# Two transformer layers on one core: the prologue of the routed attention in another order

### What does this kernel compute?

```python
def _L1_xattn_ref(x, cond, q_w, q_b, kv_w, kv_b, proj_w, proj_b):
    B, N, C = x.shape
    condN = cond.shape[1]
    H = NUM_HEADS
    hd = C // H
    scale = hd ** (-0.5)
    q = (x @ q_w + q_b).reshape(B, N, H, hd).transpose(0, 2, 1, 3)
    kv = (cond @ kv_w + kv_b).reshape(B, condN, 2, H, hd)
    k = kv[:, :, 0].transpose(0, 2, 1, 3)
    v = kv[:, :, 1].transpose(0, 2, 1, 3)
    attn = jnp.einsum('bhnd,bhmd->bhnm', q * scale, k)
    attn = jax.nn.softmax(attn, axis=-1)
    out = jnp.einsum('bhnm,bhmd->bhnd', attn, v)
    out = out.transpose(0, 2, 1, 3).reshape(B, N, C)
    return out @ proj_w + proj_b
...
x = x + _L0_xattn_ref(_layernorm(x, axis=-1), ctx_768, ...)
x = x + _L0_ffn_ref(_layernorm(x, axis=-1), ...)
x = x + _L1_xattn_ref(_layernorm(x, axis=-1), ctx_768, ...)
x = x + _L1_ffn_ref(_layernorm(x, axis=-1), ...)
return x
```

### Which lines change?

On VectorE, `key_lo` of both batches, the copy of the value bias and the addition to `obias` now stand before `combine(0)` and `statistics(0)`, which stood first. On TensorE, the keys and values of both batches stand before the product with the value bias, which stood between batch 0 and batch 1. The instructions are the same; the order in two streams is another.

```diff
--- before.py
+++ after.py
@@ -1202,14 +1202,13 @@
             pe.wait_ge(weights_in, WEIGHTS)
             pe.wait_ge(ones_set, 6 + CHUNKS)
             pe.wait_ge(packed, 8)
-            keys(0)
-            values(0)
+            for b in range(2):
+                keys(b)
+                values(b)
             pe.wait_ge(vb_set, 1)
             for k in range(KD):
                 ins = pe.matmul(o_ps[0][:, 0:D], vb_wide[:, k, :], wo_sb[:, k, :], start=(k == 0), stop=(k == KD - 1))
             ins.then_inc(vb_turned, 1)
-            keys(1)
-            values(1)
             pe.wait_ge(obias_ready, 1)
             for p in PERIODS:
                 for i in range(PAIRS):
@@ -1319,15 +1318,15 @@
                 dve.memset(v_sb[i][:], 1.0).then_inc(ones_set, 1)
             for c in range(CHUNKS):
                 dve.memset(nm[c][:], 0.0).then_inc(ones_set, 1)
+            dve.wait_ge(ones_set, 6 + CHUNKS)
+            dve.wait_ge(biases_in, BIASES)
+            for b in range(2):
+                key_lo(b)
+            dve.tensor_copy(vb_wide[:], vb_sb[:].unsqueeze(2).to_broadcast([P, KD, P])).then_inc(vb_set, 1)
+            dve.wait_ge(vb_turned, 1)
+            dve.tensor_tensor(obias[:], obias[:], o_ps[0][:, 0:D], ALU.add).then_inc(obias_ready, 1)
             combine(0)
             statistics(0)
-            dve.wait_ge(ones_set, 6 + CHUNKS)
-            dve.wait_ge(biases_in, BIASES)
-            dve.tensor_copy(vb_wide[:], vb_sb[:].unsqueeze(2).to_broadcast([P, KD, P])).then_inc(vb_set, 1)
-            key_lo(0)
-            dve.wait_ge(vb_turned, 1)
-            dve.tensor_tensor(obias[:], obias[:], o_ps[0][:, 0:D], ALU.add).then_inc(obias_ready, 1)
-            key_lo(1)
             for p in PERIODS:
                 for i in range(PAIRS):
                     if is_batch(p + 1):
```

### Where does the old version spend its time?

How to read it: one execution, slowest core, us unless ns; L and a number is a source line. 1 busy time by engine, 2 the same in 40 slices (tenths; PEclk the granted TensorE clock), 3 DMA queues, 4 the chain that set the end, 5 groups by cost and what they waited for, 6 DMA issues and landing times. The chain is left out here.

```text
span 1709.0 us, 24802 instructions
## 1 busy us (share of the span) xinstructions
PE 1405.6 (82%) x7660; PEld 1079.4 (63%) x7661; DVE 810.5 (47%) x1632; ACT 578.9 (34%) x1244; POOL 565.2 (33%) x746
## 2 busy tenths in 40 slices
PE   6999999150899999999359999267778699999988
PEld 4666666150788888888235565155556577778777
DVE  3555665461233333332465664365654366666621
ACT  2333333010222223222124555134345455555400
POOL 3111210337055555400444352333441434334300
PEclk9999999555899999999559999678889899999999
DMA  2000100614133332100736642311210123223235
GB/s 80 18 18 17 34 7 7 238 68 160 34 102 101 101 101 99 54 25 25 169 63 107 93 74 40 124 32 31 63 46 31 62 88 112 80 84 115 74 105 160
DMA packets 93746, 129.92 MB, mean 76 GB/s; under 512 B 9202, under 2 KB 72114, under 8 KB 91634
## 3 DMA queue, kind: packets, MB, share of 16 engines
q1 hardware_dynamic: 85842, 95.49, 20.8%
q0 software_dynamic: 7552, 33.56, 6.0%
q10 hardware_dynamic: 288, 0.07, 0.0%
HBM read 87.15 MB, written 29.10 MB: 68 GB/s over the span
## 5 line engine op out<-in xcount | busy, mean ns | idle before, releaser
L1930 DVE TENSOR_TENSOR l0f_prod<-l0f_silu,l0f_u 128x512 f32<-128x512 f32 x78 | 53.7, 688 | 258.0 <-ACT l0f_silu L1649 254.7
L2511 POOL TENSOR_TENSOR l1fe_w_lo<-l1f_stage,l1fe_w_hi 128x768 fp32r<-128x768 f32 x64 | 119.0, 1862 | 171.5 <-ACT l1fe_w_hi L2531 171.5
L1649 ACT ACTIVATE l0f_silu<-l0f_g 128x512 f32<-128x512 f32 x78 | 46.7, 599 | 229.6 <-PE l0f_u L1674 229.6
L2646 DVE TENSOR_TENSOR l1fe_h_lo<-l1fe_prod,l1fe_h_hi 128x512 fp32r<-128x512 f32 x64 | 89.2, 1394 | 50.4 <-ACT l1fe_h_hi L2549 50.4
L60 POOL TENSOR_TENSOR l_nwt<-l_rstd 128x2 f32<-128x2 f32 x48 | 9.3, 194 | 284.3 <-DVE l_rstd L92 281.8
L434 ACT ACTIVATE l_prob<-l_score,l_nmax 128x256 f32<-128x256 f32 x128 | 59.4, 469 | 124.0 <-DVE l_nmax L629 73.6
L1288 DVE TENSOR_REDUCE l_nm<-l_s 128x4 f32<-128x1024 f32 x64 | 78.0, 1219 | 40.9 <-PE l_s L1170 40.9
L1582 POOL TENSOR_TENSOR l0f_w_lo<-l0f_stage,l0f_w_hi 128x2048 fp32r<-128x2048 f32 x21 | 96.4, 4592 | 1.7
L1672 PE MATMUL l0f_yp<-l0f_w_hi,l0f_ht_hi 128*128 x312 | 94.3, 302 | 0.2 <-ACT l0f_y L1643 0.2
L2566 PE MATMUL l1fe_y<-l1fe_w_hi,l1fe_h_hi 128*128 128x256 f32 x256 | 77.1, 301 | 17.2 <-DVE l1fe_h_lo L2646 15.9
L1674 PE MATMUL l0f_yp<-l0f_w_lo,l0f_ht_hi 128*128 x312 | 88.0, 282 | 0.0
(11 more groups left out here) (311 smaller groups left out, 3972.7 us busy)
## 6 DMA issues: line engine op xcount, KB each, us to landing
l0f_stage<-in_L_ffn_w_gate_up POOLq DMA_DIRECT2D x16, 1024.0 KB, 5.1
l0f_stage<-in_L_ffn_w_down POOLq DMA_DIRECT2D x8, 1024.0 KB, 6.3
l1f_stage<-in_L_ffn_Wg SPq DMA_DIRECT2D x16, 512.0 KB, 4.8
l1f_stage<-in_L_ffn_Wu SPq DMA_DIRECT2D x16, 512.0 KB, 5.8
l1f_stage<-in_L_ffn_Wd SPq DMA_DIRECT2D x16, 512.0 KB, 6.8
l1f_comb<-l1fd_combt SPq DMA_DIRECT2D x8, 1024.0 KB, 4.9
l0f_sorted_x<-l0f_zeros SPq DMA_DIRECT2D x1, 4992.0 KB, 19.2
l0f_rows<-l0f_sorted_x SPq DMA_DIRECT2D x39, 128.0 KB, 2.1
```

The lines of the kernel that those rows point to most:

```text
L2511: pool.tensor_tensor(w_lo[s][:, part], stage[s][:, part], w_hi[s][:, part].bitcast(F32), ALU.subtract).then_inc(w_lo_done, 1)
L2646: dve.tensor_tensor(h_lo[i][:], prod[i][:], h_hi[i][:].bitcast(F32), ALU.subtract)\
```

### How fast was the old version?

| | us |
|---|---|
| time, median of 3 runs (1708.24 to 1711.86) | 1710.66 |
| profiled execution, its time | 1710.66 |
| profiled execution, its span | 1709.0 |
| PE busy in the span | 1405.6 (82%) |
| DVE busy | 810.5 (47%) |
| ACT busy | 578.9 (34%) |
| POOL busy | 565.2 (33%) |

### What was predicted before the run?

The prediction took the serial start-up of the routed attention as the bound: the new chain behind `key_lo(1)` starts `turn_x(0)` at 856.7 instead of 844.6 us, so 1710.7 + 12.1 = 1722.8 us, range 1717 to 1728.

### What happened to the run time?

| | before | changed |
|---|---|---|
| median, us | 1710.95 | 1723.92 |
| lowest to highest, us | 1708.24 to 1711.86 | 1723.47 to 1726.74 |
| span of the profiled execution, us | 1709.0 | 1728.0 |

A forecast was written before the change was run, and what follows sets the result against it.

The forecast's parts named there:

- The slack: Start-up of the routed attention: batch 0's normalised rows, ready at 830.95 us, had 13.6 us of slack, hiding combine and statistics.
- TensorE's earlier keys and values of batch 1 gain nothing: TensorE, start-up: moving them earlier gains nothing, since `key_lo(1)` is held by `k_hi`, behind the first stacking.
- The bias chain in series, 2.8 us: After `key_lo(1)` ends at 844.5 us: bias copy 0.3, its product on TensorE about 2.1, `obias` 0.4 us.
- Combine and statistics, 3.3 us: VectorE, behind `obias` in the new chain: batch 0's combine and statistics take 3.3 us, as before.
- Newton steps and subtraction, 6.0 us: GpSimd, after the statistics: 6.0 us as before, so `xn(0)` is ready at 856.6 us.
- Everything behind is shifted alike: From `turn_x(0)` on: it starts 12.1 us later, first scores come near 871.9 us, everything behind shifts alike.
- The clock, the strongest way to another end: TensorE from first scores: if its clock rises with them, 9.3 us come back, giving 1713.5 us; not slower: 0.02 plus 0.05.

### Why was the prediction right?

Predicted were 1722.8 us, in a range of 1717 to 1728; measured were 1723.9, 13.0 us more than before.

The main cause: the sum of the gathered rows and the statistics of batch 0, with the Newton steps on GpSimd that follow, used to run while the keys of batch 1 were still on their way. Behind `key_lo(1)`, VectorE's low part of those keys and the last thing that the start-up had waited for, they run while the rest of the start-up waits for them. With these two calls moved last and nothing else, `turn_x(0)`, the transposition with which the serial part goes on, came 9.95 us later (20.47 us after the start of `key_lo(0)`, the same step for batch 0, instead of 10.52), and the kernel was slower by a ratio of 1.0067 (1.0049 to 1.0085). With them put back in front and the rest of the change kept, 2.6 us stayed (13.11 us), for the value bias whose copy, product and addition to `obias` then stand behind `key_lo(1)`, at a ratio of 1.0013 (1.0000 to 1.0026). The parts add up: 9.95 + 2.59 = 12.54, and the whole change shows 23.13 - 10.52 = 12.61 us. The mechanism was forecast; two sizes in the sum were not as it had them, one that came out by luck and one too small.

Step by step:

- *The slack.* The prediction read from the profile that the normalised rows of batch 0 lay ready 13.6 us before `turn_x(0)` took them, and that `key_lo(1)` ended that wait. That held: with combine and statistics between the two `key_lo` their result was there at 848.01, 0.05 us before `key_lo(1)` ended, and `turn_x(0)` came 13.12 us after `key_lo(0)`, as with them in front (13.11).
- *TensorE's earlier keys and values of batch 1 gain nothing.* With TensorE's half alone `turn_x(0)` came 10.48 us after `key_lo(0)`, against 10.52, the ratio 1.0011 (0.9996 to 1.0026). `k_hi` of batch 1 waits for the DMAs that stack batch 0's `k_lo`, 6.00 us before and 6.29 in the changed kernel.
- *The bias chain in series, 2.8 us* (copy 0.3, product 2.1, addition 0.4). In the changed kernel it took from 850.59 to 853.38, 2.8 us, but this size was luck. The 2.1 was what `obias` had waited in the kernel before, and for the first 1.0 us of that wait TensorE was still at the values of batch 0; the product itself took 1.03 us there, at a granted clock of 1.00. In the changed kernel TensorE had stood idle for 5.47 us ahead of it, the granted clock was 0.50, and the same four matmuls took 2.07 us. About 1.0 of the 12.6 us is thus the price of the lower clock, which the prediction didn't reckon with. With the chain behind the statistics instead, the time from `key_lo(0)` to `turn_x(0)` fell from 23.13 to 20.53 us.
- *Combine and statistics, 3.3 us.* Measured from the end of `obias`, 853.38, to the last statistic, 856.84: 3.5 us.
- *Newton steps and subtraction, 6.0 us.* This term was sized too small: 856.84 to 863.32, 6.5 us, where the same steps had taken 825.05 to 830.95, 5.9, in the kernel before. It was taken from a place where VectorE did a short copy beside them; in the new order VectorE goes straight on to combine batch 1, and GpSimd's first four steps took 0.29 to 0.45 us each instead of 0.19 to 0.20. In three other orders the slowing moved with that combine, as the last section shows. With the terms before it, the way from the end of `key_lo(1)` to `turn_x(0)` was 12.9 us where 12.2 had been summed up.
- *Everything behind is shifted alike.* Nearly so. Counted from the stage's first memset, `turn_x(0)` moved by 45.69 - 32.43 = 13.3 us, of which 0.55 came from weights that landed later. From there to the first scores it took 14.6 us against 15.1, and from the first scores to the last addition of the stage 219.5 against 218.0.
- *The clock, the strongest way to another end.* The prediction allowed that TensorE's clock might rise with the first scores and give back up to 9.3 us. It gave nothing back. In the 30 us from the first scores TensorE had 0.50 of its clock in both kernels and was busy 18.48 and 18.53 us. In the profiled execution of the changed kernel it fell once more near the stage's end: the last projection took 3.37 us, at a granted clock of 0.57, instead of 1.97 at 1.00, which is most of those 1.5 us. Whether the other executions had this too, their times don't tell.

The profiled executions differ by 19.0 us of span, more than the medians: 5.6 lie ahead of the stage, 13.3 between its first memset and `turn_x(0)`, 1.5 between the first scores and its last addition; from `turn_x(0)` to the first scores and behind the stage the changed kernel was 0.5 and 0.8 us shorter. Without the 5.6 it is 13.4 us, near the 13.0 of the medians, but the late weights (0.55) and the late fall of the clock (1.4) are in it, so that the two lie so close is partly chance.

### What carries over to other kernels?

In the start-up of a pipeline, look at what each engine does while it waits for a chain of others: VectorE's idle 8.5 us between the two `key_lo` were the place for the independent work of batch 0, and its length didn't matter as long as it fitted. Here each engine worked through its stream in order: VectorE stood idle for 13.01 and 8.51 us although the rows of batch 0 were at hand, because their instructions stood further back. So work that feeds another engine's long step (here 6 us on GpSimd) has to stand ahead of the last wait of the start-up, not behind it. Price such a move by slack: the time between when a result was ready and when it was taken, compared with how much later it becomes ready; of the delay only what goes beyond the slack is paid. Here the normalised rows came 26.1 us later, counted from `key_lo(0)`; 13.6 us of that was slack, and the rest, 12.5, is what was paid. And take the price of a matmul at the clock that it will have in its new place: here the same product took 1.03 us in one place and 2.07 in the other.

### What did the runs show of the hardware?

TensorE's four matmuls for the value bias took 1.03 us or 2.07, by where they stood. In the kernel before, with TensorE's half alone and with combine and statistics moved last alone they followed other matmuls directly, and the granted clock was 1.00. In the changed kernel and in the three other orders of it TensorE had stood idle for 4.83 to 8.59 us ahead of them, the granted clock was 0.50, and they took 2.07 us each time.

VectorE and GpSimd slowed each other when VectorE combined two tensors from SBUF beside GpSimd. The timeline with combine and statistics moved last alone:

```profile
849.80 0.87 DVE L1257 SCALAR_TENSOR_TENSOR l_x<-l_back,routed_gate,routed_x 128x256 f32<-128x256 f32 x2
850.05 0.29 POOL L60 TENSOR_TENSOR l_nwt<-l_rstd 128x2 f32<-128x2 f32 x1 [25.01 <-DVE l_rstd L92]
850.41 0.32 POOL L62 TENSOR_TENSOR l_nwt<-l_nwt,l_halfv 128x2 f32<-128x2 f32 x1
...
850.81 0.44 POOL L64 TENSOR_TENSOR l_nwt<-l_nwt,l_three_halves 128x2 f32<-128x2 f32 x1
851.33 0.32 POOL L66 TENSOR_TENSOR l_rstd<-l_rstd,l_nwt 128x2 f32<-128x2 f32 x1
851.72 0.19 POOL L60 TENSOR_TENSOR l_nwt<-l_rstd 128x2 f32<-128x2 f32 x1
```

Four Newton steps on two columns took 0.29 to 0.44 us while the combine of batch 1 ran (849.80 to 851.59), and 0.19 when it had ended. With the bias chain behind the statistics VectorE waited for TensorE instead, and the first four took 0.19 to 0.20; the combine of batch 1 came later and slowed the end of GpSimd's work, the subtraction from 2.44 to 2.92 us:

```profile
851.35 0.19 POOL L60 TENSOR_TENSOR l_nwt<-l_rstd 128x2 f32<-128x2 f32 x1 [25.52 <-DVE l_rstd L92]
...
851.62 0.19 POOL L62 TENSOR_TENSOR l_nwt<-l_nwt,l_halfv 128x2 f32<-128x2 f32 x1
851.89 0.20 POOL L64 TENSOR_TENSOR l_nwt<-l_nwt,l_three_halves 128x2 f32<-128x2 f32 x1
852.17 0.20 POOL L66 TENSOR_TENSOR l_rstd<-l_rstd,l_nwt 128x2 f32<-128x2 f32 x1
...
853.90 0.87 DVE L1256 SCALAR_TENSOR_TENSOR l_x<-l_back,routed_gate,routed_x 128x256 f32<-128x256 f32 x2
854.09 0.34 POOL L64 TENSOR_TENSOR l_nwt<-l_nwt,l_three_halves 128x2 f32<-128x2 f32 x1
...
854.93 2.92 POOL L969 TENSOR_SCALAR l_xn<-l_x,l_mv,l_rstd 128x256 f32<-128x256 f32 x2
```

The other way round, with combine and statistics in front and the rest of the change kept, GpSimd's addition to `xb` (1.43 us) ran beside the combine of batch 1, and VectorE's two instructions took 1.88 us instead of 0.87. The Trainium skill, page "SBUF — State Buffer", section "Who interferes with whom", says that a VectorE instruction with two SBUF inputs contends with a GpSimd instruction that reads SBUF; these rows agree, with about 0.6 us lost on GpSimd in the first case and 1.0 us on VectorE in the last. No run here takes that contention away by itself.

The start of the stage also varied by itself: from its first memset to the first use of the weights on ScalarE it took 12.9 to 14.9 us in the seven profiled executions read here, with the same DMA issues ahead of it. Differences of 2 or 3 us in such a stretch are therefore better read between two instructions behind that wait than from the stage's start.
